# Level-5 sums and the residual by accumulating transfers, maxima ahead of level 6, first down tiles in pieces

## What was changed

The upper halves of level 5 are no longer added on VectorE: a transfer on GpSimd's queue reads the second half from `uscr` again and accumulates it onto the first half in SBUF (`uadd`), and VectorE does only the difference. The maxima are taken after level 5: the largest of |a+b| and |a-b| is |a|+|b|, so ScalarE takes the magnitudes of the level-5 values, `fold` adds the two and takes the maximum, and level 6 comes after its piece's magnitudes and no longer ahead of them. The layer's residual (`x2`) is written to the output `y` itself early on, and `y_store` accumulates onto it; the loads from `x2scr` are gone and `dn_evict` is one operation. Quarter 0's steps stand in other turns, its diagonal, scale and first pieces two turns earlier. The first two down tiles are run in an interleaved order of pieces, and the last Hadamard matmuls of the loop stand after the first piece. The last block of `y` is stored in four parts.

```diff
-    Q0LIST = ((("P", 0),), (("P", 1),), (("P2", 2),), (("P2", 4),), (("L5A", 0),), (("L5B", 0),),
-              (("L5B", 1),), (("L6", 0),), (("L6", 1), ("F", 0)), (("F", 1), ("L6", 2)),
-              (("F", 2),), (("L6", 3),), (("F", 3),), (("MX", 0),), (), (("DIAG", 0),),
-              (("SC", 0), ("Z", 0), ("Z", 1)), (("Z", 2), ("Z", 3)))
+    Q0LIST = ((("P", 0),), (("P", 1),), (("P2", 2),), (("P2", 4),), (), (("L5A", 0),),
+              (("L5B", 0), ("L5B", 1)), (("F", 0),), (("F", 1),), (("F", 2),), (("F", 3),),
+              (("MX", 0), ("L6", 0)), (("L6", 1),), (("DIAG", 0), ("L6", 2)),
+              (("SC", 0), ("Z", 0)), (("Z", 1),), (("Z", 2), ("L6", 3), ("Z", 3)))
+    ABS_AT = {NAB + 6 + c: c for c in range(4)}
     Q0_AT = {NAB + x: st for x, st in enumerate(Q0LIST)}
...
             g.wait_ge(x2_done, u + 1)
-            g.dma_start(out=x2scr[fo * 128:(fo + 1) * 128, h * 512:(h + 1) * 512],
+            g.dma_start(out=y[fo * 128:(fo + 1) * 128, h * 512:(h + 1) * 512],
                         in_=x2t(h, fo)).then_inc(x2s_done[4 * h + fo // 4], 16)
...
-        def xt_load(b):
-            if b >= 16:
-                return
-            if b >= 2:
-                g.wait_ge(y_done[b % 2], 16 * (b // 2))
-            qi, f4 = b // 4, b % 4
-            g.dma_start(
-                out=XT[b % 2].rearrange("p (f t) -> p f t", t=256),
-                in_=x2scr[f4 * 512:(f4 + 1) * 512,
-                          qi * 256:(qi + 1) * 256].rearrange("(f p) t -> p f t", p=128)
-            ).then_inc(xt_ld[b % 2], 16)
+        def u_add(qi):
+            src = uscr[qi * 128:(qi + 1) * 128, :].rearrange(
+                "p (a b c x) -> p a b c x", a=2, b=2, c=4)
+            for c in range(4):
+                g.wait_ge(uq_ld[c], 16 * (qi + (c < 3)))
+                g.dma_start(out=uq5(qi)[:, :, 0, c, :], in_=src[:, :, 1, c, :],
+                            accum_op=ALU.add).then_inc(uadd[c], 16)
...
                       qi * 256:(qi + 1) * 256].rearrange("(f p) t -> p f t", p=128),
-                in_=XT[b % 2].rearrange("p (f t) -> p f t", t=256)).then_inc(y_done[b % 2], 16)
+                in_=XT[b % 2].rearrange("p (f t) -> p f t", t=256),
+                accum_op=ALU.add).then_inc(y_done[b % 2], 16)
...
             g.wait_ge(x2s_done[i], 16 * 4)
-        g.wait_ge(fsp_done[0], 32)
-        g.wait_ge(fsp_done[1], 96)
-        xt_load(0)
-        xt_load(1)
+        g.wait_ge(uq_ld[0], 16)
+        g.dma_start(out=U0[:, 0:4096], in_=uscr[0:128, 4096:8192],
+                    accum_op=ALU.add, max_dma_last_dim=4096).then_inc(uadd[0], 16)
+        for c2 in range(2):
+            g.wait_ge(uq_ld[1 + c2], 16)
+            g.dma_start(out=U0[:, 8192 + c2 * 2048:10240 + c2 * 2048],
+                        in_=uscr[0:128, 12288 + c2 * 2048:14336 + c2 * 2048],
+                        accum_op=ALU.add, max_dma_last_dim=4096).then_inc(uadd[1 + c2], 16)
+        u_add(1)
         g.wait_ge(bb_done, 1)
...
         b_spill(3)
-        for b in range(16):
+        for b in range(15):
             y_store(b)
-            xt_load(b + 2)
+            if b in (3, 7):
+                u_add(2 + b // 4)
+        for x in range(4):
+            g.wait_ge(dnev_done, 61 + x)
+            g.dma_start(out=y[(12 + x) * 128:(13 + x) * 128, 768:1024],
+                        in_=XT[1][:, x * 256:(x + 1) * 256],
+                        accum_op=ALU.add).then_inc(y_done[1], 16)
         g.wait_ge(y_done[0], 16 * 8)
-        g.wait_ge(y_done[1], 16 * 8)
+        g.wait_ge(y_done[1], 16 * 11)
...
                 ln_step(1, st)
-            for st in Q0_AT.get(n, ()):
-                if st[0] == "L6":
-                    uq_abs(s_, 0, st[1])
+            if n in ABS_AT:
+                uq_abs(s_, 0, ABS_AT[n])
...
-    def absb(qi):
+    def absb(qi, c):
+        if qi == 0 and c % 2:
+            return [arena(kb, 2048).rearrange("p (n w) -> p n w", w=512) for kb in (72, 24)]
+        ab = HOLES[:, 0:8, :] if qi else arena(48, 4096).rearrange("p (n w) -> p n w", w=512)
+        return [ab[:, 0:4, :], ab[:, 4:8, :]]
+
+    def uq_abs(s_, qi, c):
         if qi == 0:
-            return arena(48, 4096).rearrange("p (n w) -> p n w", w=512)
-        return HOLES[:, 0:8, :]
-
-    def uq_abs(s_, qi, c):
-        s_.wait_ge(lvl6_done, 4 * qi + c + 1)
-        if 4 * qi + c >= 1:
+            s_.wait_ge(lvl5_done, c // 2 + 1)
+            if c >= 2:
+                s_.wait_ge(fold_done, c - 1)
+            else:
+                s_.wait_ge(fsp_done[0], 32)
+                s_.wait_ge(fsp_done[1], 96)
+        else:
+            s_.wait_ge(lvl5_done, 4 * qi + c - 1)
             s_.wait_ge(fold_done, 4 * qi + c)
-        else:
-            s_.wait_ge(fsp_done[0], 32)
-            s_.wait_ge(fsp_done[1], 96)
-        s_.activation(
-            absb(qi).rearrange("p (g v) w -> p g v w", g=4),
-            uq(qi).rearrange("p (g c v w) -> p g c v w", g=4, c=4, v=2)[:, :, c, :, :],
-            AF.Abs).then_inc(abs_done, 1)
+        src = uq(qi).rearrange("p (a b c v w) -> p a b c v w", a=2, b=2, c=4, v=2)
+        ab = absb(qi, c)
+        for a in range(2):
+            done = s_.activation(ab[a].rearrange("p (b v) w -> p b v w", b=2),
+                                 src[:, a, :, c, :, :], AF.Abs)
+        done.then_inc(abs_done, 1)
...
                 had(n - 1)
-            if n == NU - 2:
+            if n == NU - 4:
                 bank_free(t, NAB - 2)
...
                 qmax_transpose(0)
-            if n == NU - 1:
+            if n == NU - 3:
                 qmax_spread(0)
...
                          stop=True).then_inc(wm_mm, 1)
-        had(NU - 1)
-        QT = (13, 11, 10)
-        for qi in range(4):
-            for fo in range(16):
-                i = qi * 16 + fo
+        QT = (11, 9, 9)
+        first = [(0, 0), (0, 1), (0, 2), (1, 0), (1, 1), (1, 2), (0, 3), (1, 3)]
+        order = [(0,) + e for e in first] + [(0, fo, c) for fo in range(2, 16) for c in range(4)]
+        order += [(qi, fo, c) for qi in range(1, 4) for fo in range(16) for c in range(4)]
+        for qi, fo, c in order:
+            i = qi * 16 + fo
+            if c == 0:
                 t.wait_ge(wd_ld[i % 3], 16 * (i // 3 + 1))
...
                     t.wait_ge(dnev_done, i - 3)
-                if i < 4:
-                    t.wait_ge(prod_done, NU)
-                w = WDT[i % 3]
-                for c in range(4):
-                    if fo == 0:
-                        t.wait_ge(z_ready, 4 * qi + c + 1)
-                    for g in range(4):
-                        for x in range(4):
-                            if c == 1 and g == 0 and x == 0 and qi < 3 and fo == QT[qi] + 1:
-                                qmax_spread(qi + 1)
-                            kk = 16 * g + 4 * c + x
-                            mm = t.matmul(pbk[i % 4][:, 0:256], w[:, kk * 128:(kk + 1) * 128],
-                                          zpart(qi, g, c)[:, x * 256:(x + 1) * 256],
-                                          start=(c == 0 and g == 0 and x == 0),
-                                          stop=(c == 3 and g == 3 and x == 3))
+                else:
+                    t.wait_ge(prod_done, NU - 1 + i // 2)
+            if fo == 0:
+                t.wait_ge(z_ready, 4 * qi + c + 1)
+            if c == 3 and qi < 3 and fo == QT[qi] + 1:
+                qmax_spread(qi + 1)
+            w = WDT[i % 3]
+            for g in range(4):
+                for x in range(4):
+                    kk = 16 * g + 4 * c + x
+                    mm = t.matmul(pbk[i % 4][:, 0:256], w[:, kk * 128:(kk + 1) * 128],
+                                  zpart(qi, g, c)[:, x * 256:(x + 1) * 256],
+                                  start=(c == 0 and g == 0 and x == 0),
+                                  stop=(c == 3 and g == 3 and x == 3))
+            if i == 0 and c == 0:
+                had(NU - 1)
+            if c == 3:
                 mm.then_inc(dn_done, 1)
...
         def level5a():
-            v.wait_ge(uq_ld[0], 16)
-            fly(U0[:, 0:4096], U0[:, 4096:8192])
+            v.wait_ge(uadd[0], 16)
+            v.scalar_tensor_tensor(U0[:, 4096:8192], U0[:, 4096:8192], -2.0, U0[:, 0:4096],
+                                   op0=ALU.mult, op1=ALU.add)
         def level5b(c2):
-            v.wait_ge(uq_ld[1 + c2], 16)
-            fly(U0[:, 8192 + c2 * 2048:8192 + c2 * 2048 + 2048],
-                U0[:, 12288 + c2 * 2048:12288 + c2 * 2048 + 2048])
+            v.wait_ge(uadd[1 + c2], 16)
+            A = U0[:, 8192 + c2 * 2048:10240 + c2 * 2048]
+            B = U0[:, 12288 + c2 * 2048:14336 + c2 * 2048]
+            v.scalar_tensor_tensor(B, B, -2.0, A, op0=ALU.mult,
+                                   op1=ALU.add).then_inc(lvl5_done, 1)
...
             U = uq5(qi)
-            v.wait_ge(uq_ld[c], 16 * (qi + (c < 3)))
-            v.tensor_tensor(U[:, :, 0, c, :], U[:, :, 0, c, :], U[:, :, 1, c, :], op=ALU.add)
-            v.drain()
```

(98 more changed lines are left out.)

## The computation

```python
h = _layernorm(x, axis=-1) * (1 + cb) + sb
gate = bitlinear(h, w_gate); up = bitlinear(h, w_up)
intermediate = silu(gate) * up                      # 8192 per token
t = fwht(intermediate)                              # a+b, a-b over 13 levels
scale = 128 / max(|t|)                              # per token
q = clip(round(t * scale), -128, 127) / scale
x = x + gb * (q @ weight_quant(w_down).T)
```

## The kernel as it stood

| what | value |
|---|---|
| time, median of 3 runs | 3156.41 us (3152.85 to 3160.7) |
| the profiled execution's own time; its span | 3153.1 us; 3151.6 us |
| cores, shortest to longest | 3130.5 to 3151.6 us |
| TensorE busy, whole span | 2978.8 us (95%) |
| VectorE busy, whole span | 1794.1 us (57%) |
| last 672 us: TensorE; VectorE busy | 618.68 us; 481.54 us |
| VectorE, 128x2048 float32 of level 5 or 6, of a fold, or of a quantisation | 2.29 us each |
| VectorE, 128x4096 float32, level 5 of quarter 0 | 4.42 us each |
| VectorE, the two operations of `dn_evict` | 0.42 and 0.485 us |
| ScalarE, magnitudes of one piece, 128x4096 | 3.62 us |
| first down matmul; last | starts at 2654.1 us; 3143.5 us |

### Profiler output for the unedited kernel

How to read it: one execution, slowest core, us unless ns; L and a number is a source line. 1 busy time by engine, 2 the same in 40 slices (tenths; PEclk the granted TensorE clock), 3 DMA queues, 4 the chain that set the end, 5 groups by cost and what they waited for, 6 DMA issues and landing times.

```text
span 3151.6 us, 49663 instructions; the slowest of 8 cores (3130.5 to 3151.6 us)
## 1 busy us (share of the span) xinstructions
PE 2978.8 (95%) x19204; PEld 1736.5 (55%) x19204; DVE 1794.1 (57%) x1863; ACT 1402.2 (44%) x1583; POOL 180.3 (6%) x260
## 2 busy tenths in 40 slices
PE   6889999999999999999897999999999987989999
PEld 1334444444688888554343444444444433878888
DVE  4533332323133325555667887687688698988841
ACT  4334343433345546576867566665665411111100
POOL 0000000000000001100011120010011000000000
PEclk8999999999999999999999999999999998999999
DMA  9889897979989995779997898799899664676753
GB/s 297 282 298 329 279 323 253 328 245 325 294 259 285 286 287 181 265 248 326 313 329 252 284 303 286 245 288 318 284 276 321 229 233 163 235 245 211 277 180 134
DMA packets 177255, 850.78 MB, mean 270 GB/s; under 512 B 16512, under 2 KB 57472, under 8 KB 95488
## 3 DMA queue, kind: packets, MB, share of 16 engines
q1 hardware_dynamic: 97552, 680.06, 66.3%
q0 software_dynamic: 28672, 113.26, 10.6%
q10 hardware_dynamic: 50800, 54.27, 5.7%
HBM read 746.87 MB, written 100.66 MB: 269 GB/s over the span
## 4 chain that ended last, share of the span: by engine, by line
PE 61%; DMA 18%; DVE 8%; DVEq 4%; ACT 4%; issue 3%; SPq 1%; ACTq 1%; POOL 0%; POOLq 0%
PE PS L1509 22%; PE PS L1258 14%; PE PS L1566 7%; PE PS L1338 7%; DMA AR<-wmP 3%; DMA AR<-qscr 3%; PE PS L1452 3%; DMA AR<-wgP 3%; DMA AR<-wuP 3%; DMA AR<-wP 2%; DMA AR<-wdP 2%; PE PS L1364 1%; PE PS L1272 1%; DVEq L2190 1%; ACT AR L1088 1%
## 5 line engine op out<-in xcount | busy, mean ns | idle before, releaser
L1509 PE MATMUL PS<-AR 128*128 128x512 bf16 x4096 | 914.8, 382 | 2.1 <-ACT AR L1055 2.1
L1509 PEld LDWEIGHTS PS<-AR 128*128 128x128 bf16 (+1 forms) x4096 | 395.4, 99 | 505.6 <-issue 57.2
L1258 PE MATMUL PS<-AR 128*128 128x512 bf16 x2784 | 608.7, 382 | 19.0 <-ACT AR L930 19.0
L901 ACT ACTIVATE AR<-AR 128x2048 f32<-128x2048 f32 x192 | 373.1, 1945 | 335.8 <-DMA AR<-wgP 189.3
L1566 PE MATMUL PS<-AR 128*128 128x256 bf16 x4096 | 462.2, 277 | 27.9 <-DVE AR L2108 17.8
L1258 PEld LDWEIGHTS PS<-AR 128*128 128x128 bf16 x2784 | 274.0, 99 | 352.4 <-issue 29.1
L1566 PEld LDWEIGHTS PS<-AR 128*128 128x128 fp8e4 x4096 | 406.2, 99 | 83.4 <-issue 31.0
L1088 ACT ACTIVATE AR<-AR,ppt 128x2048 int16<-128x2048 f32 x192 | 376.6, 1989 | 51.0 <-DMA AR<-wgP 22.5
L1663 DVE TENSOR_TENSOR AR<-AR 128x2048 bf16<-128x2048 f32 x80 | 184.7, 2308 | 357.3 <-ACT AR L896 357.3
L1338 PE MATMUL PS<-AR 128*128 128x256 bf16 x3072 | 349.0, 275 | 0.0
L1452 PE MATMUL PS<-AR 128*128 128x512 bf16 x1536 | 339.8, 382 | 9.7 <-ACT AR L1055 9.7
(11 more groups left out here) (194 smaller groups left out, 2416.6 us busy)
## 6 DMA issues: line engine op xcount, KB each, us to landing
AR<-wgP SPq DMA_DIRECT2D x128, 1024.0 KB, 10.6
AR<-wuP SPq DMA_DIRECT2D x128, 1024.0 KB, 10.8
AR<-wdP SPq DMA_DIRECT2D x128, 1024.0 KB, 9.7
AR<-wmP SPq DMA_DIRECT2D x96, 1024.0 KB, 10.7
AR<-wP SPq DMA_DIRECT2D x80, 1024.0 KB, 11.4
AR<-tD SPq DMA_DIRECT2D x64, 1024.0 KB, 5.5
AR<-uscr ACTq DMA_DIRECT2D x12, 2048.0 KB, 27.0
tD<-AR POOLq DMA_DIRECT2D x64, 256.0 KB, 9.5
```

What stands on the lines that cost most here:

```text
L901: s_.activation(sl, sl, AF.Abs, accum_out=redp[:, m:m + 1]).then_inc(mean_done, 1)
L1258: mm = t.matmul(bank, wt[:, ci * 128:(ci + 1) * 128], HH[:, half, q, ci, :], start=(k == 0), stop=(k == 47))
L1509: mm = t.matmul(bank[:, :], w[:, ci * 128:(ci + 1) * 128], H2Q[h][:, ci * 512:(ci + 1) * 512], start=(ci == 0), stop=(ci == 15))
```

## Forecast, written ahead of the run

TensorE was taken to set the end, waiting for VectorE's late quantisation. Gains of 24 us less 10 us of new TensorE idle gave 14 us off: 3142 us, 3120 to 3170 in eight of ten cases.

## Timing with the edit

New time over old: 1.0206, so slower.

The changed kernel takes 3226.64 us (median of 4) beside 3157.47 us before on the same chip: ratio 1.0206, 95% interval 1.0181 to 1.0231, so 65 us slower. The interval rests on those of 3209.82, 3216.71 and 3236.57 us; the last is the profiled one. In its trace cores 6 and 7, of which 7 is the slowest and the one shown, had a granted clock of 0.85 from 3080 to 3160 us where the other six had 1.00.

The account below looks back on a forecast made before the run.

Parts of the forecast that it names:

- The gains, put at 24 us: TensorE's gaps from 2640 us on: 14 us off the first, 6 the second, 3 the third, 1 from the last store.
- 9 of the 24 us: Later quarters: VectorE loses some 16 us of work in each, taking 6 us off the second gap and 3 off the third.
- Accumulating at half the plain rate: Quarter 0's accumulating transfers: assumed to run at half the rate of a plain load, where 4 MB takes 14.9 us.
- Quarter 0: first sum near 2580 us, last near 2597, VectorE there near 2560, 10 us of TensorE lost: Quarter 0's level 5: VectorE arrives before its accumulated sums land, and later steps wait; 10 us of new TensorE idle.
- One turn of slack: Quarter 0: a turn of slack was to cover part of VectorE's wait for sums, leaving 10 us of TensorE idle.
- with slack in the down tiles: Quarters 1 to 3: sums follow 2 MB loads landing in 27 us, with slack in the down tiles; no cost charged.
- The strongest way to the other side: Accumulation at a quarter of the plain rate: VectorE waits 20 us longer in quarter 0, later maxima late; end near 3175 us.
- The late transposition: In the 3175 us case, each later quarter's maxima come after their transposition tile; no separate size given.

## Looking back

### Why the prediction was wrong

The main cause of the slower time is the second transfers of level 5, which re-read half of each quarter and add it in SBUF. With all level-5 sums back on VectorE and all else as changed, the kernel took 0.9927 of the time before; with the transfers 1.0206. They cost 88 us and the rest of the change gains 23 us.

Point by point:

- **The gains, put at 24 us.** Measured at 23 us (0.73% of 3157) with the sums still on VectorE. That the totals agree is in part luck: the interval allows 7 to 39 us, and 9 of the 24 us were to come from work taken off VectorE in the later quarters, of which that kernel has only the smaller part. A gain of this size does not need the sums moved at all. It comes from the order of quarter 0's steps, the maxima ahead of level 6, the residual and the pieces together; they were not measured one by one, save that putting the residual back alone made no difference (1.0204) while the transfers were there.
- **Accumulating at half the plain rate.** Right: 198 GB/s against 356 GB/s. But it was not what set the waits. As plain copies the same transfers still left the kernel at 1.0118, so the rate is 28 us of the 88, and VectorE's wait for the first of them only fell from 23.6 to 19.5 us.
- **Quarter 0: first sum near 2580 us, last near 2597, VectorE there near 2560, 10 us of TensorE lost.** The times were close: VectorE went idle at 2562.1 us and got the first sum at 2585.7, and the last sum was used at 2595.6. The cost was mis-sized. TensorE's wait for VectorE's products in that loop rose from 11.3 us to 30.2, and putting quarter 0's sums back alone won 25 us, not 10. One turn of slack does not cover a stall of 23.6 us. TensorE's granted clock was also down at 0.50 (1.2 of 2.4 GHz) from 2580 to 2595 us, after it had stood still, and back at 1.00 from 2600 us.
- **Quarters 1 to 3: "with slack in the down tiles", put at nothing.** This is the step that failed. They cost 63 us. The prediction set the loads' 27 us against the down tiles, but the right comparison is with VectorE, which works in program order: before the change it was busy for 30 to 38.5 of every 40 us from 2680 to 3040 us. The load of quarter 2's first piece starts when the first piece of quarter 1 is quantised (2807.8 us), and VectorE turns to level 5 only 19 us later. The load landed just then, the second transfer behind it took another 38.9 us beside the loads of the other three pieces, and VectorE stood still for 40.4 us. In quarter 3 it stood still for 36.2 us, up to 12 of them because the second transfer stands behind an output store in GpSimd's program and went out 12 us after the load had landed. The maximum then came late for its transposition (29.3 us of TensorE, 10.4 with the sums back) and tiles were evicted late (32.5 us, 4.0 with the sums back).
- **No term for the other transfers.** The sum charged the second transfers with nothing but the wait for their own result. What they do to the loads, weights and stores beside them costs most of the time even when nobody waits for them, as the runs told below the list show.
- **The strongest way to the other side, at a quarter of the plain rate, 3175 us.** The late transposition was in it and did occur, but at half the rate; the condition was the wrong one and the size too small.

What the transfers do is not only to make VectorE wait for them. Copied to a place that nobody reads, they still left the kernel at 1.0195: level-5 loads, stores and down weights came later instead, 54.5, 38.8 and 21.7 us of waits against 27.5, 4.8 and 4.8 without them. Those copies also write to DRAM, which adds load of their own, and averaged over the eight cores they cost 58 us where the transfers that VectorE waits for cost 74. As accumulating transfers in quarters 1 to 3 into SBUF that nobody reads, they left it 1.3% to 1.6% slower, as when they are waited for (1.0128). GpSimd's waits for the loads without the transfers gave 0.9973, so blocking that queue is the smaller part. The DMA engines had little room where the transfers were put: in the kernel before, their share was 0.73 from 2640 to 3000 us, and 0.50 to 0.96 in windows of 40 us. The Trainium skill, page "DMA: Bandwidth & Descriptors", section "Issuing engines are not separate DMA queues", says that transfers started by any engine end up on the same 16 DMA engines and interleave. By that rule, moving work from VectorE to GpSimd's queue loads the weights' and the loads' engines; the trace agrees, with the down weights from SyncE's queue landing in a median of 10.6 us from 2640 to 3000 us against 8.4 with the sums back, and the level-5 loads from ScalarE's queue in 40.9 against 34.2. TensorE's own wait for down weights, 4.6 us against 4.8, did not grow in the changed kernel; there the load reached it through VectorE.

How much of the remaining 60 us is the load on the DMA engines and how much is the stores' place behind the transfers in one queue stays open. The stores landed in a median of 24.3 us from 2640 to 3000 us against 8.6 with the sums back. The run with accumulating transfers unwaited was 1.3% to 1.6% slower, with 45.0 us of VectorE's waits on stores, and does not separate the two; a run with the stores on another queue was not tried, nor one with quarter 3's second transfers ahead of the store.

### What to carry to other kernels

A sum given to an accumulating transfer is free for VectorE only if the transfer's result is there when VectorE comes for it; count load plus second transfer from the moment the buffer comes free, with the loads that run beside them, and set that against the time at which the next engine comes, not against the length of the stage. Look too at what the transfer stands behind in its queue. Here the DMA share was already 0.73 from 2640 to 3000 us, and 9 us of saved sums per quarter bought 12 MB of loads in place of 8; with nobody waiting for the second transfers, the waits came back at the other loads and the stores. When a change bundles several edits, run it with the one suspect undone: here the rest was worth 0.7% by itself.

### What the runs showed of the hardware

Accumulating transfers of float32 from DRAM to SBUF took 1.8 times the DMA engines' time of plain copies of the same bytes (198 against 356 GB/s over all 16 engines, by difference of the queue's shares). With the share at 1.07 the core moved 236 to 238 GB/s at 2575 to 2585 us, where plain traffic at 1.03 had moved 365 to 410 GB/s at 2560 to 2570. Two weight loads of 256 KB issued beside them (2572 to 2585 us) took 10.6 us to land, and two beside the plain copies (2555 to 2575 us) 8.1 us. The time to landing of the 1 MB transfers hardly changed, a median of 20.2 us accumulating and 19.9 us plain, as they ran beside the level-5 loads. Output stores of 512 KB went out in packets of about 1 KB when they accumulated (1595 packets for 1.58 MB at 3100 to 3200 us) where plain stores and residual loads of the kernel before made 3.6 KB each (1013 for 3.69 MB). With the residual's loads and plain stores put back the kernel took 1.0204 in place of 1.0206, so this cost nothing measurable here.
